# First cross-attention without GpSimd's products and clippings, first feed-forward with three product buffers

**Profile.** How to read it: one execution, slowest core, us unless ns; L and a number is a source line. 1 busy time by engine, 2 the same in 40 slices (tenths; PEclk the granted TensorE clock), 3 DMA queues, 4 the chain that set the end, 5 groups by cost and what they waited for, 6 DMA issues and landing times. The chain is left out here.

```text
span 1817.2 us, 22159 instructions
## 1 busy us (share of the span) xinstructions
PE 1601.2 (88%) x7568; PEld 610.3 (34%) x7568; DVE 1202.3 (66%) x1550; ACT 841.7 (46%) x1241; POOL 823.4 (45%) x324
## 2 busy tenths in 40 slices
PE   5999998999388886789999999899999997799898
PEld 2454444444134441122222222222222221344443
DVE  4668999999355557677777777677776641543543
ACT  1221211312334442477777777777777776111110
POOL 0022035523312222767788777687777878000000
PEclk9999999999789996799999999999999999899999
DMA  8242221330311114312222222221222142000000
GB/s 326 74 126 78 84 84 53 111 129 27 107 31 22 27 27 101 112 39 60 68 68 71 76 76 76 77 76 44 63 68 65 48 94 56 1 23 0 23 24 23
DMA packets 136395, 124.36 MB, mean 68 GB/s; under 512 B 61774, under 2 KB 112226, under 8 KB 136294
## 3 DMA queue, kind: packets, MB, share of 16 engines
q1 hardware_dynamic: 131302, 112.56, 22.0%
q10 hardware_dynamic: 4992, 10.49, 1.7%
HBM read 73.49 MB, written 10.76 MB: 46 GB/s over the span
## 5 line engine op out<-in xcount | busy, mean ns | idle before, releaser
L1492 ACT ACTIVATE c_prob<-c_scores,ctx_scales 128x512 f32<-128x512 f32 (+1 forms) x832 | 530.9, 684 | 218.5 <-PE c_scores L1548 215.8
L1399 DVE TENSOR_REDUCE c_piece_max<-c_unit 128x1 f32<-128x804 f32 x512 | 488.2, 987 | 206.4 <-PE c_unit L1531 203.0
L1337 POOL TENSOR_TENSOR c_prob_sum<-c_prob_sum,c_prob 128x2048 f32<-128x2048 f32 x96 | 434.7, 4528 | 89.5 <-ACT c_prob L1492 85.5
L1548 PE MATMUL c_scores<-c_queries,c_keys 97*128 97x512 f16 (+1 forms) x832 | 320.7, 391 | 40.5 <-ACT c_prob L1492 33.2
L1531 PE MATMUL c_unit<-c_khigh,c_qdiag 128*128 128x402 f16 x1024 | 274.2, 351 | 42.8 <-DVE c_piece_max L1399 32.6
L1557 PE MATMUL c_out<-c_prob,c_VT 128*32 128x512 f32 (+1 forms) x1664 | 225.1, 613 | 0.1
L1548 PEld LDWEIGHTS c_scores<-c_queries,c_keys 97*128 97x128 f16 (+1 forms) x832 | 80.9, 98 | 368.6 <-ACT c_prob L1492 323.3
L688 PE MATMUL a_S<-a_ctxT,a_xnT 128*128 128x401 f32 x512 | 190.9, 517 | 14.4 <-ACT a_prob L645 11.0
L718 PE MATMUL a_o<-a_ctx,a_probT 128*128 128x512 f32 (+1 forms) x416 | 181.2, 592 | 0.0
L1531 PEld LDWEIGHTS c_unit<-c_khigh,c_qdiag 128*128 128x128 f16 x1024 | 90.5, 100 | 150.6 <-DVE c_piece_max L1399 90.0
L688 PEld LDWEIGHTS a_S<-a_ctxT,a_xnT 128*128 128x128 f32 x512 | 95.7, 196 | 82.6 <-issue 15.6
(11 more groups left out here) (197 smaller groups left out, 1970.4 us busy)
## 6 DMA issues: line engine op xcount, KB each, us to landing
c_k<-in_keys SPq DMA_DIRECT2D x16, 801.0 KB, 6.8
c_keys<-c_khigh SPq DMA_DIRECT2D x128, 100.1 KB, 2.2
a_ctx<-in_ctx SPq DMA_DIRECT2D x12, 1024.0 KB, 5.8
c_VT<-in_values SPq DMA_DIRECT2D x16, 768.0 KB
a_ctxT<-in_ctxT SPq DMA_DIRECT2D x12, 802.0 KB, 4.5
c_keys<-c_krest SPq DMA_DIRECT2D x64, 100.1 KB, 2.2
a_weights<-in_L_ffn_weight SPq DMA_DIRECT2D x3, 1408.0 KB, 14.2
weights_back<-a_weights SPq DMA_DIRECT2D x3, 1408.0 KB, 8.4
```

The costliest lines, as they stand in the source:

```text
L1337: nc.gpsimd.tensor_tensor(psum4[:], a[:], prob[(j * MC + c) % RING][:], ALU.add).then_inc(sums_taken, 2 if i == 1 else 1)
L1399: nc.vector.tensor_reduce(piece_max[j % 2][:, k // 2, k % 2:k % 2 + 1], U[bank(unit)][:, :, 0:PIECE], axis=AX.XY, op=ALU.max).then_inc(uni ...
L1492: nc.scalar.activation(prob[(j * MC + c) % RING][0:w, h, :], STp[h % 2][0:w, :], ACT.Exp, scale=score_scale[0:w]).then_inc(exp_done, 1)
L1548: nc.tensor.matmul(STp[h % 2][0:w, :], K[p][:, h, c * P:c * P + w], Q[p][:, h, :], start=True, stop=True).then_inc(scores_ready, 1)
```

**Timings so far.**

| what | us |
|---|---|
| kernel before, median of 3 | 1826.86 (1821.62 to 1829.44) |
| the profiled execution, its time and its span | 1819.05, 1817.2 |
| PE busy in the span | 1601.2 (88%) |
| DVE, ACT, POOL busy in the span | 1202.3, 841.7, 823.4 |
| stage 1 | from 0 to 467.1 |
| PE busy from 50 to 450 (timeline of 25 us stretches) | 389.3 of 400 |
| DVE busy from 175 to 450 | 270.6 of 275 |
| PE busy from 475 to 700, most of stage 2 | 178.4 of 225 |
| granted clock of PE, 450 to 475 / 475 to 500 | 0.62 / 0.84 of full |
| an absolute maximum of 128x804 f32 on DVE, mean | 0.987 |

**Reference program.**

```python
x = x + tanh(g_xattn[0]) * L0_xattn(layernorm(x), ctx, mask)   # stage 1: softmax(x ctx^T / sqrt(512)) ctx, 1601 context rows
x = x + tanh(g_ffn[0]) * L0_ffn(layernorm(x), w_up, w_down)    # stage 2
x = x + tanh(g_xattn[1]) * L1_xattn(layernorm(x), ctx)         # stage 3, untouched
x = x + tanh(g_ffn[1]) * L1_ffn(layernorm(x), w1, w2, w3)      # stage 4, untouched

def hbitlinear(x, w, bits=8):              # L0_ffn: hbitlinear, square(relu), hbitlinear
    xh = fwht(x)                           # Hadamard transform of the row
    scale = 127 / clip(max(abs(xh), axis=-1), 1e-5)
    xq = clip(round(xh * scale), -127, 127) / scale
    s = clip(mean(abs(w)), 1e-5)
    wq = clip(round(w / s), -1, 1) * s     # prepared in stage 1: w_up and w_down, "bits"
    return xq @ wq.T

# L1_ffn's three weights pass through nf4, also prepared in stage 1:
# blocks of 64 are divided by their absolute maximum (block scaler), each value goes
# to the nearest of 16 levels, and is multiplied by the scaler, itself quantized and back.
```

**Change tried.** Stage 1: the division by the block scalers and the multiplication by the restored scalers of each of the six NF4 pieces are done by DVE, in its own first and last bite. Bites go from step 2 to step 14. The clipping of the ternary weights is done by ACT as two Relu and one Identity between its copies of turned probabilities, and the store follows the fourth copy. GpSimd keeps the four normalizations. Stage 2: LAG is 3, with three buffers Y of 1024 columns, and two buffers T of 512; the 1024 turned columns of a unit 2 pass in two halves ("turns"), each with its own copy and low part. The omitted lines are declarations, semaphores and indices that follow from this.

```diff
-        BITES_AT = {3: 4, 4: 3, 5: 4, 6: 3, 7: 4, 8: 4, 9: 4, 10: 3, 11: 4, 12: 4, 13: 4, 14: 4, 15: 3}
-        TOPS_AT = {0: [0, 1], 1: [2], 3: [3]}
-        for b in range(1, B):
-            TOPS_AT.update({4 * b: [4 * b, 4 * b + 1], 4 * b + 1: [4 * b + 2, 4 * b + 3]})
+        BITES_AT = {2: 2, 3: 4, 4: 3, 5: 4, 6: 3, 7: 4, 8: 4, 9: 4, 10: 3, 11: 4, 12: 4, 13: 4, 14: 4}
+        TOPS_AT = {}
+        for b in range(B):
+            TOPS_AT.update({4 * b: [4 * b, 4 * b + 1], 4 * b + 1: [4 * b + 2], 4 * b + 2: [4 * b + 3]})
...
-            def clip_bits(m):
-
-                j = m % 2
-                pool.wait_ge(bit_scaled, m + 1)
-                if m > 1:
-                    pool.wait_ge(bit_stored[j], 16 * (m // 2))
-                bit_steps_pool.link(nc.gpsimd.tensor_scalar(bit[j][:], bit[j][:], MAGIC, -1.0, ALU.subtract, ALU.max))
-                nc.gpsimd.tensor_scalar(bit_out[j][:], bit[j][:], 1.0, None, ALU.min).then_inc(bit_done, 1)
...
-            def scale(n):
-                piece = blocks(wr[:, n, :])
-                nc.gpsimd.tensor_tensor(piece, piece, spread(srecip[:, n, :]), ALU.mult).then_inc(scaled_ready, 1)
-
-            def weigh(n):
-                pool.wait_ge(levels_ready, n + 1)
-                nc.gpsimd.tensor_tensor(blocks(wr[:, n, :]), blocks(picked[:]), spread(deq[:, n, :]), ALU.mult).then_inc(weight_ready, 1)
-
-            normalize(0)
-            normalize(1)
-            pool.wait_ge(deq_loaded, 48)
-            scale(0)
-            scale(1)
-            weigh(0)
-            scale(2)
-            normalize(2)
-            weigh(1)
-            scale(3)
-            clip_bits(0)
-            weigh(2)
-            scale(4)
-            clip_bits(1)
-            normalize(3)
-            clip_bits(2)
-            weigh(3)
-            scale(5)
-            clip_bits(3)
-            clip_bits(4)
-            weigh(4)
-            clip_bits(5)
-            clip_bits(6)
-            weigh(5)
-            clip_bits(7)
+            for b in range(B):
+                normalize(b)
...
-                    dve.wait_ge(scaled_ready, n + 1)
+                    if n == 0:
+                        dve.wait_ge(nf4_steps, 1)
+                    lv.link(nc.vector.tensor_tensor(blocks(x), blocks(x), spread(srecip[:, n, :]), ALU.mult))
                     lv.did(pick(x, 0, neg))
                     lv.did(pick(x, 15, pos))
...
-                    dve.sem_inc(levels_ready, 1)
+                    if n == 0:
+                        dve.wait_ge(deq_loaded, 48)
+                    nc.vector.tensor_tensor(blocks(x), blocks(picked[:]), spread(deq[:, n, :]), ALU.mult).then_inc(weight_ready, 1)
...
                 if k == 2:
+                    bite(*bites.pop(0))
                     scalers()
...
+            def clip_bits(m, step):
+                j = m % 2
+                tile, bias = bit[j][:], clip_bias[:, step:step + 1]
+                if step < 2:
+                    if step == 0:
+                        act.wait_ge(bit_scaled, m + 1)
+                    else:
+                        act.wait_ge(bit_clipped, 2 * m + 1)
+                    nc.scalar.activation(tile, tile, ACT.Relu, bias=bias, scale=1.0 - 2.0 * step).then_inc(bit_clipped, 1)
+                else:
+                    act.wait_ge(bit_clipped, 2 * m + 2)
+                    if m > 1:
+                        act.wait_ge(bit_stored[j], 16 * (m // 2))
+                    nc.scalar.activation(bit_out[j][:], tile, ACT.Identity, bias=bias, scale=-1.0).then_inc(bit_done, 1)
...
-                if 2 <= m:
-                    store_bits(m - 2)
...
                         turned_prob(k - 1, n)
+                        if 1 <= m <= len(bits):
+                            clip_bits(m - 1, n) if n < 3 else store_bits(m - 1)
...
-            store_bits(len(bits) - 1)
...
-        LAG = 2
+        LAG = 3
+        TURNED = D // P
...
-        Y = [ps(f"b_y{j}", [P, I]) for j in range(2)]
-        T = [ps(f"b_t{j}", [P, I]) for j in range(2)]
+        Y = [ps(f"b_y{j}", [P, I]) for j in range(LAG)]
+        T = [ps(f"b_t{j}", [P, D]) for j in range(2)]
...
+        turns = {}
+        for u in quantized:
+            first = turns_end if turns else 0
+            turns_end = first + (1 if u[0] == 0 else IC // TURNED)
+            turns[u] = range(first, turns_end)
...
+                for part, n in enumerate(turns[u]):
+                    dve.wait_ge(t_copied, n + 1)
+                    chunks = slice(part * TURNED, (part + 1) * TURNED)
+                    src = T[n % 2][:].rearrange("p (c k) -> p c k", k=P)
+                    nc.vector.tensor_tensor(low[:, t, chunks], src, high[:, t, chunks], ALU.subtract).then_inc(rest_ready, 1)
...
+                for part, n in enumerate(turns[u]):
+                    act.wait_ge(t_full, n + 1)
+                    dst = (xp if stage == 0 else gp)[0][:, t, part * TURNED:(part + 1) * TURNED]
+                    nc.scalar.copy(dst, T[n % 2][:].rearrange("p (c k) -> p c k", k=P)).then_inc(t_copied, 1)
...
+                for part, n in enumerate(turns[u]):
+                    if n >= 2:
+                        pe.wait_ge(rest_ready, n - 1)
+                    for c in range(TURNED):
+                        at_column = (part * TURNED + c) * P
+                        last = nc.tensor.transpose(T[n % 2][:, c * P:(c + 1) * P], src[:, at_column:at_column + P], ident[:])
+                    last.then_inc(t_full, 1)
...
-                if i >= 2:
-                    before = units[i - 2]
+                if i >= LAG:
+                    before = units[i - LAG]
```

More of the change, by code:

```diff
@@ L143, in cross_attention_0 @@
         magic = sb("a_magic", [P, 1])
+        clip_bias = sb("a_clip_bias", [P, 3])
         flat_in = nc.dram_tensor("a_scalers", [3, BLOCKS], BF16).ap()
@@ L158, in early @@
             return tile[:].bitcast(U8)[0:QP, at:at + 6 * SBLOCK * nbytes].bitcast(dt).rearrange("q (k e s) -> q k e s", k=3, e=2)
-        srnd, sint = early(level[0], 0, F32, 4), early(level[1], 0, F32, 4)
-        sq, cen, ssteps, sdeq = [early(tile, 0, BF16, 2) for tile in (neg, pos, picked)] + [early(picked, 6 * SBLOCK * 2, BF16, 2)]
+        rounding = 6 * SBLOCK * 4
+        srnd, sint = early(picked, 0, F32, 4), early(picked, rounding, F32, 4)
+        ssteps, sdeq = early(picked, 2 * rounding, BF16, 2), early(picked, 2 * rounding + rounding // 2, BF16, 2)
+        sq = sb("a_sq", [QP, 3, 2, SBLOCK], BF16)
+        cen = sb("a_cen", [QP, 3, 2, SBLOCK], BF16)
         mask_bias = sb("a_mask_bias", [B, MP], BF16)
@@ L211, in cross_attention_0 @@
         ctx_scale_steps = sem("a_ctx_scale_steps")
-        bit_pool_steps = sem("a_bit_pool_steps")
+        bit_clipped = sem("a_bit_clipped")
         bit_scales_ready = sem("a_bit_scales_ready")
         level_steps = sem("a_level_steps")
-        scaled_ready = sem("a_scaled_ready")
-        levels_ready = sem("a_levels_ready")
         weight_ready = sem("a_weight_ready")
@@ L296, in _ @@
             sp.dma_start(ssums[:], flat_sums.rearrange("(o r) k -> o r k", o=1).broadcast_to([P, P, 3])).then_inc(scaler_flat, 16)
-            sp.dma_start(sq.rearrange("q k e s -> q k (e s)"), flat_in.rearrange("k (q s) -> q k s", q=QP)).then_inc(scaler_flat, 16)
+            sp.dma_start(sq[:].rearrange("q k e s -> q k (e s)"), flat_in.rearrange("k (q s) -> q k s", q=QP)).then_inc(scaler_flat, 16)
             sp.wait_ge(sout_ready, 3)
@@ L327, in _ @@
             steps = Steps(pool, pool_steps)
-            bit_steps_pool = Steps(pool, bit_pool_steps)
             steps.link(pool.memset(magic[:], MAGIC))
+            for i, value in enumerate((1.0 - MAGIC, 2.0, 1.0)):
+                steps.link(pool.memset(clip_bias[:, i:i + 1], value))
             steps.link(pool.memset(nhalf[:], -0.5))
-            def clip_bits(m):
-                j = m % 2
-                pool.wait_ge(bit_scaled, m + 1)
-                if m > 1:
-                    pool.wait_ge(bit_stored[j], 16 * (m // 2))
-                bit_steps_pool.link(nc.gpsimd.tensor_scalar(bit[j][:], bit[j][:], MAGIC, -1.0, ALU.subtract, ALU.max))
-                nc.gpsimd.tensor_scalar(bit_out[j][:], bit[j][:], 1.0, None, ALU.min).then_inc(bit_done, 1)
             def normalize(b):
@@ L425, in scalers @@
                 steps.settle()
-                steps.link(nc.vector.tensor_reduce(smax[:], cen.rearrange("q k e s -> q (k e) s"), axis=AX.X, op=ALU.max, apply_absolute_value=True))
+                steps.link(nc.vector.tensor_reduce(smax[:], cen[:].rearrange("q k e s -> q (k e) s"), axis=AX.X, op=ALU.max, apply_absolute_value=True))
                 steps.link(nc.vector.reciprocal(sfac[:], smax[:]))
@@ L447, in pick, with blocks, spread @@
                 return nc.vector.tensor_scalar(out[:], x, at, NF4[to], test, ALU.mult)
+            def blocks(piece):
+                return piece.rearrange("p (n e) -> p n e", e=BLOCK)
+            def spread(factors):
```

(46 more changed lines are left out.)

**Effect.** New time over old: 0.9939, so faster.

The changed kernel takes 1815.33 us (median of 7 runs, 1808.36 to 1816.88) against 1826.57 for the kernel before (7 runs): a ratio of 0.9939, 95% interval 0.9921 to 0.9958. It is faster by 11.2 us, and the forecast was 24. The time lies inside the forecast range, but the size of the gain does not hold.

A forecast was written before the change was run, and what follows sets the result against it. Stage 1 was taken as bound by PE with DVE close behind, its end set by GpSimd's trailing work; stage 2 by a ping-pong loop. 1826.9 - 13 (stage 1) - 11 (stage 2) = 1803 us, between 1788 and 1816.

The forecast's parts named there:

- minus 13 from the first stage: Stage 1: sum of the forecast gains there, 13 us less, with DVE staying as full as before.
- minus 11 from the second: Stage 2: 11 us less, from halved copies and low parts (5.5 us) and earlier turns at three phase changes (2 us each).
- LAG 3 turns the first rows of a phase one unit earlier: Stage 2, phase changes: first rows turned behind one square fewer, gaining perhaps 2 us at each of three changes.
- Halves of T: Stage 2: halved copy and low part overlap, gaining about 0.35 us per unit 2, 16 of them, 5.5 us.
- A third buffer Y doesn't shorten it: Stage 2: a third product buffer was said not to shorten the ping-pong loop of ACT and DVE.
- The loop through ACT and DVE: Stage 2: low part, scale, move, next copy follow one another; a pair of units takes 9.7 us.
- The first two picks of each NF4 piece: Stage 1, DVE: picks lasting 5.1 and 4.2 us beside GpSimd's multiplications, 0.94 otherwise; about 44 us return without those.
- the products moved to DVE: Stage 1: twelve products moved over to DVE cost 1.7 or 3.5 us each, 20 to 42 us.
- The tail behind the last addition to x: End of stage 1: the wait for GpSimd's last work and stores shrinks from 11 us to 0.5, gaining 10.5.
- ACT's clippings: Stage 1, last step: ACT has room for the clippings; they delay its copies by about 1 us.
- The other side that the prediction named: Slow DVE products and denser bites delay row maxima 3 us in 12 steps, halves stall PE; near 1842; slower: chance 0.05.
- PE's 10.7 idle us shrink by perhaps 2: Stage 1: PE's idle time of 10.7 us falls by perhaps 2, as DVE stays as full as before.

**Why the prediction was wrong.**

The forecast was 1803 us: minus 13 from the first stage (cross-attention), minus 11 from the second (feed-forward). The kernel took 1815.3 against 1826.6. The main cause of this small gain is that two effects work against each other: moving GpSimd's work makes stage 1 end 21.3 us earlier (at 445.8 in place of 467.1), and the longer distance between turning a unit's rows and multiplying them makes stage 2 11.1 us longer (240.7 for 229.6). With the changed stage 1 and the old stage 2 the kernel took 1800.3. That the time fell inside the forecast range, 1788 to 1816, is luck: stage 2 missed by 22 us, and stage 1 made up for 8 of them.

**The step that failed: "LAG 3 turns the first rows of a phase one unit earlier: perhaps 2 us in each of three phase changes."** A unit is one product of the feed-forward for one tile of 128 rows; its turn is PE's transposition of its rows, and LAG is how many units later the product is issued. The step was priced as a gain of 6 us, and the distance cost 10 to 14. The step looked at the middle of the stage alone and left out that PE works its queue in order. A turn placed earlier stands ahead of products that are ready. At the start and in the last batch such a turn waits for a result that comes from a product issued just before it, by way of ACT's square and GpSimd's butterfly (2.1 and 2.5 us). PE waited 10.2 and 4.8 us at these two turns with products ready behind them, and did the next ones at the lower clock level. The first wait is there in the old order too, 6.0 us, as GpSimd normalizes the next batch first (which holds up the squared rows for 3.3 us in both kernels); the difference is in what is left undone while it lasts. With the distance set back to 2, three buffers and halves kept, stage 2 took 226.6 us in place of 240.7. With distance 3 kept and the products of the last batch let ahead of its turns, the stretch that holds them went from 35.8 to 25.5 us, and with what follows up to the end of the stage the gain was 6.4. At the start, where distance 3 had lost 8 us, the same edit recovered 2.2, and letting only one more product ahead of the first turn 5.5; what distance 3 costs there beyond that is not settled. In the middle no gain showed: batches followed each other every 54.1 and 54.9 us, before every 54.8.

**Halves of T: right in the pair, wrong in the sum.** The buffers of turned rows (T) were halved so that ACT's copy and DVE's low part overlap, forecast at 0.35 us per pair and 5.5 in all. A pair, one unit of each of two interleaved phases, went from 9.71 to 9.35 us. But at distance 2 with two product buffers (Y) stage 2 took 230.15 with halves and 230.04 with whole buffers: inside the first three batches the halves gain 0.1, 2.6 and 1.6 us, and at each change to the next batch they lose 1.3 (29.1 us for 27.9 at the first two). Why is open.

**"A third buffer Y doesn't shorten it": nearly.** At distance 2 it brought 3.6 us, 230.15 to 226.59; with the order of ACT and DVE put right it brought, together with the halves, 0.5, which equal code also differs by.

**The loop through ACT and DVE: right, and worth more than the whole change.** The pair was read as four steps one behind the other: DVE's low part, DVE's maximum, ACT's move of the product out of PSUM, ACT's copy of the next turned rows. At distance 2 with three product buffers, letting ACT copy the next unit's rows before it moves this unit's product cut the pair from 9.35 to 6.9 us and the stage from 226.6 to 205.0, kernel 1776.6. With the old buffers, and DVE also taking the next maximum before it rounds, the stage took 205.2, kernel 1780.7. The prediction named the bound and then priced an edit that leaves it standing.

**Stage 1: right in kind, 8 us too small.** The first two picks of each NF4 piece on DVE gave back 45.0 us (44 forecast) and the products moved to DVE cost 37.1 (20 to 42). The tail behind the last addition to x went from 11.0 us to 0.5, as forecast. PE's waits for ACT's copies in the last step, where a delay of 1 us was forecast for ACT's clippings, are 1.1 us in place of 0.3. The other side that the prediction named, that DVE's products and denser bites delay each row maximum, did not come: PE's waits for exponentials went from 11.0 us to 3.9. The trace of before shows the collision of the two engines, here two products of GpSimd and two picks of DVE that take 0.9 us each when nothing is in their way:

```profile
227.94 4.89 POOL L360 TENSOR_TENSOR a_weights<-a_picked,a_deq 128x2816 bf16<-128x2816 bf16 x1 [25.05 <-DVEq L471]
232.79 5.55 POOL L356 TENSOR_TENSOR a_weights<-a_weights,a_srecip 128x2816 bf16<-128x2816 bf16 x1
```

```profile
228.02 5.57 DVE L447 TENSOR_SCALAR a_neg<-a_weights 128x2816 bf16<-128x2816 bf16 x1 [0.22 <-DVE a_picked L469]
233.51 5.59 DVE L447 TENSOR_SCALAR a_pos<-a_weights 128x2816 bf16<-128x2816 bf16 x1
```

Each pick ends 0.76 us after a product. The Trainium skill, "SBUF — State Buffer", section "SBUF: two separate sides", says that GpSimd and some DVE instructions share a port pair under a lock that is held for the whole instruction, so that the loser blocks; for the products the trace agrees. The forecast missed that the clippings slow DVE as well: with them back on GpSimd alone, DVE's bites (its background work on the NF4 pieces) were 10.9 us longer and stage 1 ended at 452.3; with the products back alone it ended at 451.9; with neither at 443.5. And "PE's 10.7 idle us shrink by perhaps 2" is the term that was mis-sized. PE waited once for 6.7 us for an exponential that a late DVE had held up, near 308 us, and then ran at the lower clock; from 300 to 350 us it was busy for 42.3 us before and 49.0 after, with the granted clock at 0.93 and 1.00. That one place is worth 9 us. Another 2 come from DVE, which no longer has bites to finish ahead of its last two additions.

**What to carry to other kernels.**

Deeper software pipelining moves operations ahead of others in a queue that is worked in order. Before raising the distance, list for each moved operation the last producer on which it depends, at the start, the drain and where two phases meet, and let whatever is ready go first. When two engines take turns, look at their orders before adding buffers: the one operation that a neighbour waits for should come first in its queue; here that was worth 22 us, and the third buffer with halves 0.5 once it was done. And count GpSimd's work beside a full DVE as a cost to DVE: here 61 us of GpSimd's products cost it 45, and 62 us of its clippings 11.

**What the runs showed of the hardware.**

- DVE's bf16 minimum, maximum and sum of two plain tensors of 2816 columns took 1.62 us, and its products with a factor repeated over 64 columns 3.09, whether that factor was bf16 or f32. The Trainium skill, "VectorE: DVE Perf Modes", section "Mode 2×_1P — pack two bf16 into one 32-bit read", asks for 16-bit types and a step of plus or minus one in the operands of the faster mode; the products with the bf16 factor agree. No run has a product of two plain tensors, so that it is the step and not the multiplication is not shown here.
- GpSimd's clippings of 1024 f32 columns overlap with DVE's picks instead of stopping them: 61.6 us of them cost DVE 10.9 us, while twelve products of 61.4 us cost it 45. The first of the two passes over a block took 3.64 to 6.40 us, 4.34 on average; the last of them, beside a DVE without bites, took 3.64, but so did two beside a busy one.
